# Feed-forward passes of 512 and 256 rows in place of tiles of 256 rows, with the product kept in PSUM

## The diff under test

Tiles of 256 rows become passes: 6 shared passes of 512 rows, then 8 routed passes of 512, then single (256) and wide (512) passes in turn, 16 and 15 of them. That is 23 wide and 16 narrow routed passes, each with one set of weights, so 39 sets where there were 62. The table of which rows and which expert a pass takes is computed anew: an expert's rows go to wide passes, a rest of up to 256 rows to a narrow one. A wide pass takes one chunk of 128 hidden columns in a step (11 steps), a narrow one two chunks (6 steps). Banks 0 to 2 hold a and banks 3 to 5 hold b, turn by turn; VectorE writes the product over b in its bank, and `g_hi` and `g_lo` are made from there. The down sums of all passes are in bank 6 (before: 4 and 5), both kinds of transposes in bank 7. The shared passes are written out one by one on every engine, as are the 8 lead passes; the table is made in the second pass, and the padding rows are stored in one go.

```diff
-ROUTED = (B * T * TOPK + E * (GT - 1)) // GT
-ROUTED += ROUTED % 2
-SHARED = NTILES * P // GT
+PT = 2 * GT
+SHARED = NTILES * P // PT
+UNITS_MAX = (B * T * TOPK + E * (GT - 1)) // GT
+SINGLES = E
+PAIRED = (UNITS_MAX - SINGLES) // 2
+LEAD = PAIRED - (SINGLES - 1)
+ROUTED = PAIRED + SINGLES
+SPILL = SINGLES // 2
+LISTED = PAIRED + SPILL + SINGLES
...
+Pass = namedtuple("Pass", "q base steps off s x_loads w ws w_loads rows r added")
+def shared_pass(j):
+    return Pass(j, FC * j, FC, FC * j % 3, j % 2, j // 2 + 1, 0, 0, 1, PT, None, 0)
+def lead_pass(i):
+    q, w = SHARED + i, i + 1
+    return Pass(q, FC * q, FC, FC * q % 3, q % 2, q // 2 + 1, w, w % 2, w // 2 + 1, PT, i, 64 * i)
+LEAD_END = SHARED + LEAD
+TURN = FC + PAIRS
+def single_pass(k):
+    return Pass(2 * k + LEAD_END, TURN * k + FC * LEAD_END, PAIRS, 1, LEAD_END % 2, k + LEAD_END // 2 + 1,
+                2 * k + LEAD + 1, (LEAD + 1) % 2, k + (LEAD + 1) // 2 + 1, GT, 2 * k + LEAD, 96 * k + 64 * LEAD)
+def pair_pass(k):
+    return Pass(2 * k + LEAD_END + 1, TURN * k + FC * LEAD_END + PAIRS, FC, 2, (LEAD_END + 1) % 2,
+                k + (LEAD_END + 1) // 2 + 1, 2 * k + LEAD + 2, LEAD % 2, k + (LEAD + 2) // 2 + 1, PT, 2 * k + LEAD + 1,
+                96 * k + 64 * LEAD + 32)
+def last_use(one, prev, c):
+    if c >= 3:
+        return one.base + c - 2
+    if prev is None:
+        return 0
+    used = max(d for d in range(prev.steps) if (prev.off + d) % 3 == (one.off + c) % 3)
+    return one.base + used + 1 - prev.steps
...
+def chunks_of(one, c):
+    return [c] if one.steps == FC else [k for k in (2 * c, 2 * c + 1) if k < FC]
+def extent(one, c):
+    ks = chunks_of(one, c)
+    return (P if ks[-1] < FC - 1 else F_LAST), len(ks) * one.rows
...
-        act_a = over("pos_in", F3, "act_a", [P, 2, 2 * GT])
-        xe = over("pos_in", F3 + 4 * GT, "xe", [P, 2, 2, ROW])
-        x_hi = over("spread_q_hi", 0, "x_hi", [P, 2, GT], F32R)
-        x_lo = over("spread_q_lo", 0, "x_lo", [P, 2, GT], F32R)
-        product = over("wT", 0, "product", [P, 2, 2 * GT])
...
-        g_hi = over("probsT", 0, "g_hi", [P, 2, 2 * GT], F32R)
-        g_lo = over("probsT", 4 * GT, "g_lo", [P, 2, 2 * GT], F32R)
-        yT = over("posT", 0, "yT", [P, 2, GT])
+        act_a = over("pos_in", F3, "act_a", [P, 3, PT])
+        xe = over("pos_in", F3 + 3 * PT, "xe", [P, 2, 4, ROW])
+        x_hi = over("spread_q_hi", 0, "x_hi", [P, 2, PT], F32R)
+        x_lo = over("spread_k_hi", 0, "x_lo", [P, 2, PT], F32R)
...
+        g_hi = over("probsT", 0, "g_hi", [P, 3, PT], F32R)
+        g_lo = over("hi_qu", 0, "g_lo", [P, 3, PT], F32R)
+        y_rows = over("v_diag", F3, "y_rows", [P, 2, 4, D])
+        yT = over("wT", 0, "yT", [P, 2, PT])
...
+            def up(one, c, first_bank, hi, lo, sem_):
+                n, buf = one.rows, first_bank + (one.off + c) % 3
+                for i, k in enumerate(chunks_of(one, c)):
+                    dst = bank[buf][0:width(k), i * n:(i + 1) * n]
                     cols_ = slice(k * P, k * P + width(k))
-                    mm(dst, hi[:, cols_], x_hi[:, s, :], start=True, stop=False)
-                    mm(dst, hi[:, cols_], x_lo[:, s, :], start=False, stop=False)
-                    ins = mm(dst, lo[:, cols_], x_hi[:, s, :], start=False, stop=True)
+                    mm(dst, hi[one.ws][:, cols_], x_hi[:, one.s, 0:n], start=True, stop=False)
+                    mm(dst, hi[one.ws][:, cols_], x_lo[:, one.s, 0:n], start=False, stop=False)
+                    ins = mm(dst, lo[one.ws][:, cols_], x_hi[:, one.s, 0:n], start=False, stop=True)
                 ins.then_inc(sem_, 1)
-            def down(j, s, ws, w, c):
+            def down(one, c, fresh):
+                n, buf = one.rows, (one.off + c) % 3
                 if c == 0:
-                    wait(pe, y_sb, j - 1)
-                    if w is not None:
-                        wait(pe, w23_lo_ready, 4 * w + 3)
-                if c == (FC + 1) // 4 and w is not None:
-                    wait(pe, w23_lo_ready, 4 * w + 4)
-                pe.wait_ge(g_lo_ready, PAIRS * j + c + 1)
-                for i, k in enumerate(chunks(c)):
-                    dst, rows = bank[4 + s][:, 0:GT], width(k)
-                    wh, wl = hi3[ws][0:rows, k * D:(k + 1) * D], lo3[ws][0:rows, k * D:(k + 1) * D]
-                    gh, gl = (x_[0:rows, c % 2, i * GT:(i + 1) * GT] for x_ in (g_hi, g_lo))
+                    wait(pe, y_sb, one.q)
+                    if fresh:
+                        wait(pe, w23_lo_ready, 4 * one.w + 3)
+                if fresh and PAIRS in chunks_of(one, c):
+                    wait(pe, w23_lo_ready, 4 * one.w + 4)
+                pe.wait_ge(g_lo_ready, one.base + c + 1)
+                for i, k in enumerate(chunks_of(one, c)):
+                    dst, rows = bank[6][:, 0:n], width(k)
+                    wh, wl = hi3[one.ws][0:rows, k * D:(k + 1) * D], lo3[one.ws][0:rows, k * D:(k + 1) * D]
+                    gh, gl = (x_[0:rows, buf, i * n:(i + 1) * n] for x_ in (g_hi, g_lo))
                     mm(dst, wh, gh, start=k == 0, stop=False)
                     mm(dst, wh, gl, start=False, stop=False)
                     ins = mm(dst, wl, gh, start=False, stop=k == FC - 1)
                 ins.then_inc(down_ps, 1)
-            def tile(j, s, ws, w, prev_ws, after):
-                first = isinstance(j, int) and j == 0
-                wait(pe, x_ready, j + 1)
-                for c in range(PAIRS):
-                    if w is not None and c == 0:
-                        pe.wait_ge(w1_lo_ready, 2 * w + 2)
-                    wait(pe, silu_ready, PAIRS * j + c - 1)
-                    up(s, c, 0, hi1[ws], lo1[ws], a_ps)
-                    if w is not None and c == 0:
-                        pe.wait_ge(w23_lo_ready, 4 * w + 2)
-                    wait(pe, product_ready, PAIRS * j + c - 1)
-                    up(s, c, 2, hi2[ws], lo2[ws], b_ps)
+            def ffn_pass(one, prev, nxt, fresh=True):
+                wait(pe, x_ready, one.q + 1)
+                for c in range(one.steps):
+                    if fresh and c == 0:
+                        pe.wait_ge(w1_lo_ready, 2 * one.w + 2)
+                    wait(pe, silu_ready, last_use(one, prev, c))
+                    up(one, c, 0, hi1, lo1, a_ps)
+                    if fresh and c == 0:
+                        pe.wait_ge(w23_lo_ready, 4 * one.w + 2)
+                    wait(pe, g_lo_ready, last_use(one, prev, c))
+                    if prev is None and c == 2:
+                        pe.wait_ge(x_ready, 2)
+                    up(one, c, 3, hi2, lo2, b_ps)
                     if c >= 2:
-                        down(j, s, ws, w, c - 2)
-                    elif not first:
-                        down(j - 1, 1 - s, prev_ws, None, PAIRS - 2 + c)
-                    if c == 1 and after is not None:
-                        transposes(j + 1, 1 - s, after)
-                    if c == 3 and not first:
-                        y_transposes(j - 1, 1 - s)
-                    late_slot(j, c)
+                        down(one, c - 2, fresh)
+                    elif prev is not None:
+                        down(prev, prev.steps - 2 + c, False)
+                    if c == 1 and prev is not None and nxt is not None:
+                        transposes(nxt, 7)
+                    if c == 4 and prev is not None:
+                        y_transposes(prev, one.q + 2 if nxt is not None else 0)
+                    late_slot(one, c)
...
+            pe.wait_ge(misc_free, jobs_before(B) + J_PREV)
+            for j in range(1, SHARED - 1):
+                ffn_pass(shared_pass(j), shared_pass(j - 1), shared_pass(j + 1), False)
+            ffn_pass(shared_pass(SHARED - 1), shared_pass(SHARED - 2), lead_pass(0), False)
+            ffn_pass(lead_pass(0), shared_pass(SHARED - 1), lead_pass(1))
+            for i in range(1, LEAD - 1):
+                ffn_pass(lead_pass(i), lead_pass(i - 1), lead_pass(i + 1))
+            ffn_pass(lead_pass(LEAD - 1), lead_pass(LEAD - 2), single_pass(0))
+            ffn_pass(single_pass(0), lead_pass(LEAD - 1), pair_pass(0))
+            with pe.Fori(0, SINGLES - 2) as k:
+                ffn_pass(pair_pass(k), single_pass(k), single_pass(k + 1))
+                ffn_pass(single_pass(k + 1), pair_pass(k), pair_pass(k + 1))
+            ffn_pass(pair_pass(SINGLES - 2), single_pass(SINGLES - 2), single_pass(SINGLES - 1))
+            last = single_pass(SINGLES - 1)
+            ffn_pass(last, pair_pass(SINGLES - 2), None)
+            down(last, PAIRS - 2, False)
+            down(last, PAIRS - 1, False)
+            y_transposes(last, 0)
...
+            def g_high(one, c, prev):
+                act.wait_ge(product_ready, one.base + c + 1)
+                wait(act, down_ps, last_use(one, prev, c))
+                (rows, w), buf = extent(one, c), (one.off + c) % 3
+                nc.scalar.copy(g_hi[0:rows, buf, 0:w], bank[3 + buf][0:rows, 0:w]).then_inc(g_hi_ready, 1)
```

(181 more changed lines are left out.)

359 lines of the change are left out of this document (172 added, 187 removed).

## What the kernel has to compute

```python
def _swiglu(x, w1, w2, w3):
    a = x @ w1
    return a * jax.nn.sigmoid(a) * (x @ w2) @ w3      # D = 128, H = 1365, float32
gate_out = x @ gate_w + routing_bias
top_v, top_i = jax.lax.top_k(gate_out, K)             # K = 4 of E = 16
...
out = _swiglu(x, sw1, sw2, sw3)
for e in range(E):
    out = out + _swiglu(x, w1[e], w2[e], w3[e]) * weights[..., e:e + 1]
```

## The kernel as it stood

| | before |
|---|---|
| time, median of 3 runs | 1583.82 us (1581.67 to 1584.0) |
| span of the profiled execution | 1579.0 us |
| TensorE matmul busy | 1435.9 us (91%) |
| VectorE busy | 1216.8 us (77%) |
| ScalarE busy | 1087.0 us (69%) |
| GpSimd busy | 850.6 us (54%) |
| DMA moved | 255.60 MB |

### Profiler output for the unedited kernel

One profiled execution on the slowest core, in us unless ns is written; L12 is line 12 of the kernel. 1 busy time (PEld: TensorE's weight loads), 2 busy tenths in 40 slices (PEclk: granted clock), 3 DMA queues, 4 the chain that ended last, 5 costly groups with the idle time before them and its releaser, 6 DMA issues.

```text
span 1579.0 us, 35037 instructions
## 1 busy us (share of the span) xinstructions
PE 1435.9 (91%) x9623; PEld 1184.8 (75%) x9623; DVE 1216.8 (77%) x2788; ACT 1087.0 (69%) x2281; POOL 850.6 (54%) x749
## 2 busy tenths in 40 slices
PE   6668999999999999999999999999999999999984
PEld 3334555555555599998888988888888988888884
DVE  2651566667567877679999999999999999999984
ACT  3236766767677455567777787777777787777763
POOL 4331014422443430016777777777777777777764
PEclk8765999999999999999999999999999999999997
DMA  1006756776688211425666655656666655556642
GB/s 47 19 5 233 245 185 226 244 255 199 226 287 273 82 42 30 151 66 173 180 181 181 176 171 167 169 167 177 178 181 181 175 172 168 167 167 177 178 127 50
DMA packets 218158, 255.60 MB, mean 162 GB/s; under 512 B 14821, under 2 KB 175751, under 8 KB 217991
## 3 DMA queue, kind: packets, MB, share of 16 engines
q1 hardware_dynamic: 197190, 239.93, 48.0%
q0 software_dynamic: 20928, 15.22, 5.5%
HBM read 183.77 MB, written 72.85 MB: 163 GB/s over the span
## 4 chain that ended last, share of the span: by engine, by line
PE 28%; DMA 24%; DVE 19%; issue 16%; POOL 6%; ACT 4%; DVEq 1%; SPq 1%; POOLq 1%; ACTq 0%
DMA token_sums<-y_rows,row_id 23%; PE bank L872 6%; DVE product L1475 6%; PE bank L860 5%; PE bank L844 4%; DVE same L1442 2%; POOL lo L628 2%; PE bank L853 2%; DVE y_rows L1460 2%; DVE g_lo L1430 2%; PE bank L801 2%; POOL rstd L587 1%; ACT g_hi L1132 1%; PE bank L802 1%; PE bank L923 1%
## 5 line engine op out<-in xcount | busy, mean ns | idle before, releaser
L1430 DVE TENSOR_TENSOR g_lo<-product,g_hi 128x512 fp32r<-128x512 f32 (+1 forms) x444 | 407.1, 917 | 96.5 <-ACT g_hi L1132 94.5
L1132 ACT CAST g_hi<-product 128x512 fp32r<-128x512 f32 (+1 forms) x444 | 259.9, 585 | 245.0 <-DVE product L1475 244.8
L940 PE MATMUL bank<-g_hi,hi 128*128 128x256 f32 (+1 forms) x814 | 240.5, 295 | 57.8 <-DVE g_lo L1430 56.3
L1475 DVE TENSOR_TENSOR product<-act_a,bank 128x512 f32<-128x512 f32 (+1 forms) x444 | 281.5, 634 | 9.3 <-PE bank L924 5.9
L628 POOL TENSOR_TENSOR lo<-raw,hi 128x768 fp32r<-128x768 f32 x189 | 242.0, 1300 | 64.0 <-ACT hi L1073 64.0
L924 PE MATMUL bank<-x_hi,lo_hnT 128*128 128x256 f32 (+1 forms) x946 | 265.4, 281 | 0.0
L1155 ACT ACTIVATE act_a<-bank 128x512 f32<-128x512 f32 (+1 forms) x444 | 246.8, 556 | 3.1 <-PE bank L924 3.1
L941 PE MATMUL bank<-g_lo,hi 128*128 128x256 f32 (+1 forms) x814 | 227.8, 280 | 0.0
L942 PE MATMUL bank<-g_hi,lo 128*128 128x256 f32 (+1 forms) x814 | 227.3, 279 | 0.0
L688 POOL DMA_INDIRECT token_sums<-y_rows,row_id x124 | 193.2, 1558 | 46.6 <-issue 34.3
L940 PEld LDWEIGHTS bank<-g_hi,hi 128*128 128x128 f32 (+1 forms) x814 | 153.0, 188 | 84.6 <-POOL lo_HX L628 31.2
(11 more groups left out here) (230 smaller groups left out, 3656.7 us busy)
## 6 DMA issues: line engine op xcount, KB each, us to landing
raw<-in_ffn_w SPq DMA_DIRECT2D x124, 682.5 KB
pos_scores<-pos_out SPq DMA_DIRECT2D x64, 768.0 KB
raw<-in_ffn_w SPq DMA_DIRECT2D x62, 640.0 KB
pos_in<-pos_scores SPq DMA_DIRECT2D x192, 187.0 KB, 3.2
xe<-dispatched_x SPq DMA_DIRECT2D x62, 144.0 KB
raw<-in_ffn_w SPq DMA_DIRECT2D x62, 42.5 KB
dispatched_x<-pad_rows SPq DMA_DIRECT2D x17, 144.0 KB, 1.9
token_sums<-y_rows,row_id POOLq DMA_INDIRECT x124, 7.1
```

Of the source, the lines that this page charges most:

```text
L940: mm(dst, wh, gh, start=k == 0, stop=False)
L1132: nc.scalar.copy(g_hi[0:rows, c % 2, 0:w], product[0:rows, c % 2, 0:w]).then_inc(g_hi_ready, 1)
L1430: v.tensor_tensor(g_lo[0:rows, c % 2, 0:w], product[0:rows, c % 2, 0:w], g_hi[0:rows, c % 2, 0:w].bitcast(F32), ALU.subtract).then_inc(g_l ...
L1475: v.tensor_tensor(product[0:rows, c % 2, 0:w], act_a[0:rows, c % 2, 0:w], bank[2 + c % 2][0:rows, 0:w], ALU.mult).then_inc(product_ready, 1)
```

## Measured

Change in run time: -5.2%.

The kernel after takes 1499.29 us (median of four runs, 1495.69 to 1507.12) against 1582.95 us before (median of four runs; that of the first three was 1583.82 us): a ratio of 0.9479, 95% interval 0.9454 to 0.9505. The profiled spans are 1493.9 and 1579.0 us. The first matmul of the feed-forward stage starts at 554.2 us before and at 554.5 us after; TensorE's last instruction starts at 1560.4 us before and at 1469.8 us after. So TensorE was through 90.6 us sooner, and 5.5 us were given back behind it.

The account below looks back on a forecast made before the run. TensorE was taken as nearly, not fully, the limit of the expert feed-forward stage. Gains of 28 + 70 + 5 less 3 made 100 us, so 1584 - 100 = 1484 us, 8 times in 10 between 1455 and 1525 us.

Parts of the forecast that it names:

- Matmuls of 512 columns start closer together than two of 256: TensorE in the 29 wide passes: 0.225 us between starts, not 0.234, over 99 matmuls a pass, giving about 28 us.
- Waits taken from the wide passes: TensorE's idle before down-matmuls: 1.2 of 1.6 us of waits go, for 58 of 74 tiles' worth, some 70 us.
- the idle time before the weight loads of the matmul with w3: TensorE before the down-matmuls' weight loads: 56.6 us over 44 tiles, counted among the waits that g_lo ends.
- four helpers: Feed-forward passes: g_lo from PSUM, third bank, no short last step (some 70 us together); 23 fewer weight sets, unsized, unload engines.
- Narrow passes: The 16 narrow passes: ScalarE has about 12.5 us of work, as much as TensorE, so 5 us gained for all.
- The end loses 3 us: End of the kernel: four scatters precede the last two, which loses 3 us.
- The other side: All 45 passes: shared banks and squeezed table make TensorE wait 3 us each, 135 us, ending near 1620 us; slower 0.04.

## Review

### Why the prediction came true

1484 us were forecast, between 1455 and 1525 us, and 1499.29 us measured: 84 us gained where 100 were forecast. The direction and the size came true; but one term of the sum was more than three times too large, the largest one came out by two errors that cancel, and the causes were joined in a way that the runs refute.

**The main cause.** In the kernel before, GpSimd's weight subtractions held up `g_lo`, VectorE's subtraction that makes the low part of the product. It read both inputs from SBUF (1038 ns against 689 ns after, with the product in PSUM), and TensorE waited for it in each routed tile before the matmul with w3. With those subtractions cut to 8 columns and nothing else changed, the kernel before took 1480.49 us (one run) and its routed tile 12.08 us in place of 13.66 us. The change takes g_lo out of this by the product in PSUM. That alone isn't enough: narrow tiles with the product in PSUM took 1606.85 us, since `same`, the small VectorE operation that finds the weights of the rows and reads SBUF twice, was then held up instead (1324 ns, twice a tile). With it left out as well, and GpSimd subtracting in full, they took 1483.26 us. Nor is the width enough: wide passes with the product in SBUF took 1582.13 us against 1582.82 us before. Both together gave 1499.29 us. In a wide pass `same` takes 235 ns, as GpSimd isn't subtracting when it comes; this is read from the timeline, and no run moved `same` by itself.

**Matmuls of 512 columns start closer together than two of 256: 28 us.** This is the term that was mis-sized. The prediction took 0.225 us between starts from the listed lengths, 0.39 against 0.28 us, and rounded the gain per matmul up from 0.009 to 0.01 us. The starts themselves, in the timeline of TensorE of the kernel after:

```profile
760.01 0.40 PE L1002 MATMUL bank<-x_hi,lo_HX 128*128 128x512 f32 x1
760.24 0.40 PE L1000 MATMUL bank<-x_hi,hi_k_stack 128*128 128x512 f32 x1
760.48 0.40 PE L1001 MATMUL bank<-x_lo,hi_k_stack 128*128 128x512 f32 x1
760.71 0.39 PE L1002 MATMUL bank<-x_hi,lo_HX 128*128 128x512 f32 x1
```

0.70 us over three, and 0.232 us on average: nearly twice the 0.117 us of 256 columns. Two shared tiles took 24.14 us before, a wide pass that never waits takes 23.86 us: 0.28 us, and 29 x 0.28 = 8 us in place of 28.

**Waits taken from the wide passes: 70 us.** 2 x 13.66 - 24.14 = 3.2 us per routed wide pass, times 23, is 73 us, and no regular wait is left there. That the size came out right is in part luck. The prediction took 1.2 of 1.6 us from 58 tiles' worth; but 12 of these are shared tiles, which at 12.07 us had next to nothing to lose, and from the other 46 all of the 1.6 us went. It also put the idle time before the weight loads of the matmul with w3, 56.6 us, down to g_lo, where the row names GpSimd's subtractions for 46.8 us of it. Late weights weren't the cause: in the narrow tiles without `same` GpSimd subtracted in full, and TensorE didn't wait.

The prediction named four helpers as if each brought a part: g_lo in PSUM, a third bank, no short last step, fewer sets of weights. The narrow kernel without GpSimd's subtractions has two b banks, the short step, 62 sets to load and round, and no wait; so none of these makes TensorE wait by itself. Whether the third bank is needed once the product stays in PSUM, and whether fewer subtractions are what leaves `same` free in the wide passes, wasn't tried apart. And g_lo in PSUM by itself made the narrow kernel 24 us slower.

**Narrow passes: 5 us in all, as ScalarE is full there.** 16 x (13.66 - 13.17) = 8 us were gained. The reason given was wrong: with `same` left out in these passes they took 12.20 us and the kernel 1482.25 us, with ScalarE's work unchanged. `same` cost the kernel after the 17.0 us between.

**The end loses 3 us.** It lost 5.5 us: 18.6 us from the start of TensorE's last instruction to the end of the span before, 24.1 us after. The timeline of GpSimd of the kernel after shows the four scatters of the last wide pass ahead of the two of the last narrow one:

```profile
1468.59 1.56 POOL L758 DMA_INDIRECT token_sums<-y_rows,row_id  x1 [12.55 <-DVE y_rows L1573]
1470.46 1.56 POOL L758 DMA_INDIRECT token_sums<-y_rows,row_id  x1 [0.30 <-issue]
1474.22 1.56 POOL L758 DMA_INDIRECT token_sums<-y_rows,row_id  x1 [2.21 <-issue]
1476.09 1.56 POOL L758 DMA_INDIRECT token_sums<-y_rows,row_id  x1 [0.30 <-issue]
1480.14 1.56 POOL L758 DMA_INDIRECT token_sums<-y_rows,row_id  x1 [2.50 <-DMA token_sums<-y_rows,row_id]
1482.00 1.56 POOL L758 DMA_INDIRECT token_sums<-y_rows,row_id  x1 [0.30 <-issue]
```

Before, two scatters stood ahead of the last two. The two more take 3.7 us, and the break before the third, 2.21 us in place of 0.30, nearly all of the rest.

**The other side: 3 us of waits in every pass from the shared banks and the squeezed table.** Nothing of it: the shared and the lead passes run at 23.8 to 23.9 us without a gap, after 25.8 us for the first.

The sum as measured is 8 + 73 + 8 us, and 4 us more in the shared part (151.7 us from its first matmul to that of the routed part before, 146.0 us after, beyond what the columns give), less some 2.5 us in the routed part (a longer break at two scatters, and a last wide pass of 25.75 us), less 5.5 us at the end. That is 85 us, the difference of the spans (1579.0 - 1493.9 = 85.1 us); the medians of the times differ by 83.7 us. Why the shared part starts faster wasn't tried.

### What to carry to other kernels

Where GpSimd works on SBUF beside VectorE, look for VectorE operations with two SBUF inputs and compare their mean with the same shape elsewhere: an operation on 8 numbers per partition that takes 1.9 us here and 0.2 us there is waiting, not working. Moving one input of the large operation to PSUM handed the wait on to the next operation of that kind in the queue, so all that stand ahead of the critical one have to be out of GpSimd's way; here left out, or at a place where it isn't subtracting. And take the cost of a longer matmul from the distance of starts, not from its listed length.

### What the runs showed of the hardware

- A VectorE operation of 4 or 8 numbers per partition took up to 1.3 to 1.9 us beside GpSimd's subtractions, and 0.21 to 0.24 us without them, where both of its inputs were in SBUF. The product itself (one input in PSUM) stayed at 678 to 695 ns in every kernel.
- At a granted clock of 1.00, the 2.4 GHz level, fp32r matmuls that waited for nothing started 0.117 us apart at 256 columns and 0.232 us apart at 512, about 2.2 columns per ns, with next to no fixed part.
- The Trainium skill, page "TensorE: Matmul & The Clock Gate", section "Back-to-back issue gap", gives about 131 ns per matmul of 512 columns for a stream of weight loads and matmuls, and N / 2.4 + 2.5 ns for an isolated one at the high level, by which 512 columns would be an estimate of 216 ns. The fp32r stream of this trace shows 232 ns, nearer to the second; the measurement decides.
- Once in an execution, two scatters that follow each other were 7.5 us apart before (from 1501.5 us) and 7.4 us after (from 1093.9 us), instead of 1.9 us. VectorE waited for the rows to be added, and one tile took 20.58 us before, one wide pass 31.24 us after. What causes it wasn't tried; a break of 4.8 to 5.9 us between scatters is in all seven kernels, and its part in the difference between before and after is about 1 us.
